# Transposing the first row block's adjacency on TensorE, and two ScalarE copies put later in a block

### What does this kernel compute?

```python
# layer 0: graph attention with scores that are a sum of a row part and a column part
Wh = x @ W;  f1, f2 = Wh @ a1, Wh @ a2
e  = leaky_relu(f1[:, None] + f2[None, :], 0.2) + 0.5 * cv[:, None]
h  = elu(softmax(where(adj > 0, e, -9e15), axis=1) @ Wh)
x  = layernorm(x + h)                       # "x1"
# layer 1: cosine attention over the same adjacency
Qn, Kn = cos_normalize(x @ Wq.T), cos_normalize(x @ Wk.T)
prop = softmax(where(adj > 0, Kn @ Qn.T, -9e15), axis=1) @ x
out  = layernorm(x + 0.5 * prop + 0.5 * x)  # prop is x itself in rows with no neighbour
```

### What was edited?

In block 0 all four chunks are transposed by TensorE, one pair after the other, and the DMA transposes begin with block 1; the reloads of the chunks' quarters wait for TensorE's transposes there. In block 1 the first chunk's transposes are spread over four pairs. The two ScalarE copies of x1 are taken out of the pair-1 step: the one into `v_parts` comes at pair 4 and the one into `x_rows` at pair 6. VectorE's operation on the low part of V, which reads `v_parts`, moves behind the request for the reciprocal root and waits for a new semaphore.

```diff
         def fin_act_x1t(act, f, e):
             act.wait_ge(f.x1t_psum, e + 1)
             nc.scalar.copy(X1T[:, :], E0).then_inc(f.x1t_ready, 1)
+        def fin_act_keep_x1(act, f, e):
             nc.scalar.copy(XN[:, bass.ds(e * SUBS, SUBS), :], Y[:, :, :])
-            nc.scalar.activation(VV[:, 0, ...], Y[:, :, 0:P - 1], ACT.Copy, scale=V_SCALE)
+        def fin_act_keep_v(act, f, e):
+            nc.scalar.activation(VV[:, 0, ...], Y[:, :, 0:P - 1], ACT.Copy, scale=V_SCALE).then_inc(f.v_high, 1)
...
         def fin_dve_normed(dve, f, e, ch):
             ch.step(nc.vector.tensor_reduce(NR[:, 0, :], SQ[:, :, :], AX, ALU.add))
             yield
-            nc.vector.scalar_tensor_tensor(out=VV[:, 1, ...], in0=Y[:, :, 0:P - 1], ...)
-            yield
             ch.wait()
             ch.step(nc.vector.tensor_scalar(NR[:, 0, :], NR[:, 0, :], COS_EPS * COS_EPS, None, ALU.max))
             yield
             ch.wait()
+            root = seeded_rsqrt(...)
+            next(root)
+            yield
+            dve.wait_ge(f.v_high, e + 1)
+            nc.vector.scalar_tensor_tensor(out=VV[:, 1, ...], in0=Y[:, :, 0:P - 1], ...)
+            yield from root
...
-        def pe_pairs(u):
-            return u if u < UC else u - UC
+        def pe_pairs(b, u, first=False):
+            return u if first else UN + (b - 1) * PE_PAIRS + (u if u < UC else u - UC)
...
             # SyncE: DMA transposes
-            for q in TURNED:
-                turn(sp, 0, q)
             sp.wait_ge(shifts_ready, 1)
-            with sp.Fori(1, NB) as b:
+            for q in TURNED:
+                turn(sp, 1, q)
+            with sp.Fori(2, NB) as b:
                 for q in TURNED:
                     sp.wait_ge(w_ready, (b - 1) * UN + (q + 1) * UC)
                     turn(sp, b, q)
...
             def first_edges():                       # GpSimd: loads
-                load_behind_pe(pool, UC, 1, 0, 0)
-                load_next(pool, 1, 1, 1, 1)
-                load_behind_pe(pool, PE_PAIRS, 1, 2, 2)
-                load_next(pool, 1, 1, 3, 3)
-                load_next(pool, 2, 2, 1, 1)
+                for q in range(QC):
+                    load_behind_pe(pool, (q + 1) * UC, 1, q, q)
+                load_next(pool, 1, 2, 1, 1)
...
             # ScalarE, run_block
+                    if u == at(4) and behind > 1:
+                        fin_act_keep_v(act, fin, b - 2)
+                    if u == at(6) and behind > 1:
+                        fin_act_keep_x1(act, fin, b - 2)
...
             def transposes(b, u, first=False, second=False):   # TensorE
                 q = u // UC
                 if u % UC == 0:
                     pe.wait_ge(adj_in[q], 32 * (b + 1))
+                if first and u >= 4:
+                    pe.wait_ge(w_ready, u - 3)
+                if second and u < UC:
+                    pe.wait_ge(w_ready, UN - 3 + u)
...
             AHEAD = {0: (0, 1, 2), 1: (3,), 6: (8,), 7: (9,), 8: (10,), 9: (11,)}
             # TensorE, run_block
-                    for v in AHEAD.get(u, ()):
-                        transposes(b, v)
+                    if behind == 0:
+                        transposes(b, u, True)
+                    else:
+                        for v in (u,) if behind == 1 and u < UC else AHEAD.get(u, ()):
+                            transposes(b, v, False, behind == 1)
```

More of the change, by code:

```diff
@@ L215, in __init__ @@
                 self.x1t_psum = sem(f"x1t_psum{tag}")
+                self.v_high = sem(f"v_high{tag}")
                 self.x1t_ready = sem(f"x1t_ready{tag}")
@@ L230, in __init__ @@
                 self.qk_chain = sem(f"qk_chain{tag}")
+        v_seen = sem("v_seen")
         fin, gen = Finish(""), Finish("_wide")
@@ L252, in fin_act_x1t @@
             nc.scalar.copy(X1T[:, :], E0).then_inc(f.x1t_ready, 1)
+        def fin_act_keep_x1(act, f, e):
             nc.scalar.copy(XN[:, bass.ds(e * SUBS, SUBS), :], Y[:, :, :])
-            nc.scalar.activation(VV[:, 0, bass.ds(e * SUBS, SUBS), 0:P - 1], Y[:, :, 0:P - 1], ACT.Copy, scale=V_SCALE)
+        def fin_act_keep_v(act, f, e):
+            nc.scalar.activation(VV[:, 0, bass.ds(e * SUBS, SUBS), 0:P - 1], Y[:, :, 0:P - 1], ACT.Copy, scale=V_SCALE)\
+                .then_inc(f.v_high, 1)
         def fin_act_squares(act, f, e):
@@ L417, in fin_dve_normed @@
             yield
-            nc.vector.scalar_tensor_tensor(out=VV[:, 1, bass.ds(e * SUBS, SUBS), 0:P - 1], in0=Y[:, :, 0:P - 1],
-                                           scalar=V_SCALE, in1=VV[:, 0, bass.ds(e * SUBS, SUBS), 0:P - 1],
-                                           op0=ALU.mult, op1=ALU.subtract)
-            yield
             ch.wait()
@@ L426, in fin_dve_normed @@
             if f is fin:
-                yield from seeded_rsqrt(dve, ch, NR[:, 0, :], NR[:, 1, :], NR[:, 2, :], f.norm_ready, f.norm_seed, e)
+                root = seeded_rsqrt(dve, ch, NR[:, 0, :], NR[:, 1, :], NR[:, 2, :], f.norm_ready, f.norm_seed, e)
             else:
-                yield from rsqrt(ch, NR[:, 0, :], NR[:, 1, :], NR[:, 2, :])
+                root = rsqrt(ch, NR[:, 0, :], NR[:, 1, :], NR[:, 2, :])
+            next(root)
+            yield
+            dve.wait_ge(f.v_high, e + 1)
+            dve.sem_inc(v_seen, 1)
+            nc.vector.scalar_tensor_tensor(out=VV[:, 1, bass.ds(e * SUBS, SUBS), 0:P - 1], in0=Y[:, :, 0:P - 1],
+                                           scalar=V_SCALE, in1=VV[:, 0, bass.ds(e * SUBS, SUBS), 0:P - 1],
+                                           op0=ALU.mult, op1=ALU.subtract)
+            yield from root
             nc.vector.nop().then_inc(f.inv_ready, 1)
@@ L496, in turns_before @@
         def turns_before(q, turns):
-            return turns + NB if q in TURNED else turns
-        def pe_pairs(u):
-            return u if u < UC else u - UC
+            return turns + NB - 1 if q in TURNED else turns
+        def pe_pairs(b, u, first=False):
+            return u if first else UN + (b - 1) * PE_PAIRS + (u if u < UC else u - UC)
         def load_next(pool, turns, b, k, q):
@@ L622, in edges @@
             def edges(b, behind):
-                load_next(pool, b + 1, b + 1, 3, 3)
-                load_behind_pe(pool, b * PE_PAIRS + UC, b + 1, 0, 0)
+                load_next(pool, b, b + 1, 3, 3)
+                load_behind_pe(pool, pe_pairs(b, 2 * UC), b + 1, 0, 0)
                 if behind > 1:
@@ L628, in edges @@
                 fin_pool_rstd(pool, fin, b - 1)
-                load_next(pool, b + 2, b + 2, 1, 1)
-                load_behind_pe(pool, (b + 1) * PE_PAIRS, b + 1, 2, 2)
+                load_next(pool, b + 1, b + 2, 1, 1)
+                load_behind_pe(pool, pe_pairs(b + 1, 0), b + 1, 2, 2)
             def first_edges():
-                load_behind_pe(pool, UC, 1, 0, 0)
-                load_next(pool, 1, 1, 1, 1)
-                load_behind_pe(pool, PE_PAIRS, 1, 2, 2)
-                load_next(pool, 1, 1, 3, 3)
-                load_next(pool, 2, 2, 1, 1)
+                for q in range(QC):
+                    load_behind_pe(pool, (q + 1) * UC, 1, q, q)
+                load_next(pool, 1, 2, 1, 1)
             def last_edges():
-                load_next(pool, NB - 1, NB - 1, 3, 3)
-                load_behind_pe(pool, (NB - 2) * PE_PAIRS + UC, NB - 1, 0, 0)
+                load_next(pool, NB - 2, NB - 1, 3, 3)
+                load_behind_pe(pool, pe_pairs(NB - 2, 2 * UC), NB - 1, 0, 0)
                 fin_pool_norms(pool, fin, NB - 4)
                 fin_pool_rstd(pool, fin, NB - 3)
[L646 to L650, removed]
+                load_next(pool, NB - 1, *chunk(1))
+                load_behind_pe(pool, pe_pairs(NB - 1, 0), NB - 1, 2, 2)
+                load_next(pool, NB - 1, *chunk(3))
+                load_behind_pe(pool, pe_pairs(NB - 1, 2 * UC), *chunk(0))
                 fin_pool_norms(pool, fin, NB - 3)
                 fin_pool_rstd(pool, fin, NB - 2)
-                load_behind_pe(pool, NB * PE_PAIRS, *chunk(2))
+                load_behind_pe(pool, pe_pairs(NB, 0), *chunk(2))
             pool.wait_ge(consts, 1)
@@ L747, in opening_act @@
             fin_act_squares(act, fin, NB - 2)
+            fin_act_keep_x1(act, fin, NB - 2)
+            fin_act_keep_v(act, fin, NB - 2)
             return flag[0]
@@ L831, in unit @@
                 dve.wait_ge(ratio_ready, g + 1)
-                if u // UC not in TURNED:
-                    dve.wait_ge(t_ready, b * PE_PAIRS + pe_pairs(u) + 1)
+                if first or u // UC not in TURNED:
+                    dve.wait_ge(t_ready, pe_pairs(b, u, first) + 1)
                     edge = AT[:, u % 4, :].bitcast(u8).rearrange("p (i h) -> p h i", h=2)
@@ L837, in unit @@
                     if u % UC == 0:
-                        dve.wait_ge(tb_in[u // UC], TURN_IN * (b + 1))
+                        dve.wait_ge(tb_in[u // UC], TURN_IN * b)
                 if not (first and u < 4):
@@ L945, in opening_pe, with transposes @@
```

(20 more changed lines are left out.)

### What does the profiler show before the change?

One profiled execution on the slowest core, in us unless ns is written; L12 is line 12 of the kernel. 1 busy time (PEld: TensorE's weight loads), 2 busy tenths in 40 slices (PEclk: granted clock), 3 DMA queues, 4 the chain that ended last, 5 costly groups with the idle time before them and its releaser, 6 DMA issues.

```text
span 673.2 us, 12575 instructions
## 1 busy us (share of the span) xinstructions
PE 638.5 (95%) x4162; PEld 441.4 (66%) x4162; DVE 526.8 (78%) x960; ACT 519.9 (77%) x754; POOL 129.7 (19%) x168
## 2 busy tenths in 40 slices
PE   6898998999999999999899999999999999999994
PEld 6588997999999999998354444444444444444442
DVE  4865877879797979797987758887886888868885
ACT  2593747877767677775989879888988889888893
POOL 3120222222221212211413021031020210201000
PEclk9998999999999999999999999999999999999998
DMA  6999899999969697987997999999989989862000
GB/s 146 107 112 118 77 104 87 91 98 100 101 77 101 76 102 83 95 92 90 101 130 91 115 119 109 120 100 114 108 95 116 102 111 106 98 86 51 16 0 32
DMA packets 146370, 63.58 MB, mean 94 GB/s; under 512 B 109088, under 2 KB 146336, under 8 KB 146336
## 3 DMA queue, kind: packets, MB, share of 16 engines
q0 software_dynamic: 34816, 33.56, 57.2%
q1 hardware_dynamic: 111520, 29.60, 27.3%
HBM read 136.53 MB, written 2.10 MB: 206 GB/s over the span
## 4 chain that ended last, share of the span: by engine, by line
PE 60%; DMA 10%; DVE 10%; issue 9%; ACT 7%; SPq 2%; POOL 1%; DVEq 0%; ACTq 0%; POOLq 0%
PE x_banks L968 12%; PE t_banks L1494 7%; PE t_banks L1496 7%; PE t_banks L1495 7%; PE x_banks L1505 7%; PE x_banks L1506 7%; PE x_banks L1504 7%; DMA stage<-in_adj_dram 5%; DMA turned<-stage 4%; DVE work L842 4%; ACT work L700 2%; SPq L487 1%; PE t_banks L953 1%; POOL stage L493 1%; ACT work L1248 1%
## 5 line engine op out<-in xcount | busy, mean ns | idle before, releaser
L968 PE MATMUL x_banks<-wh,work 128*128 128x129 f32 x2048 | 247.7, 278 | 7.5 <-DVE work L842 6.5
L968 PEld LDWEIGHTS x_banks<-wh,work 128*128 128x128 f32 x2048 | 236.4, 192 | 14.0 <-issue 7.2
L493 POOL DMA_DIRECT2D stage<-in_adj_dram x128 | 92.3, 723 | 325.1 <-DMA turned<-stage 282.5
L559 ACT ACTIVATE t_banks<-turned 128x1024 f32<-128x1024 uint8 x128 | 131.5, 1028 | 6.5 <-PE t_banks L552 1.6
L1494 PE MATMUL t_banks<-qk_t 128*128 (+1 forms) x256 | 97.1, 379 | 4.0 <-ACT t_banks L559 2.7
L1495 PE MATMUL t_banks<-qk_t 128*128 (+1 forms) x256 | 97.0, 379 | 0.0
L1496 PE MATMUL t_banks<-qk_t 128*128 (+1 forms) x256 | 97.0, 379 | 0.0
L1504 PE MATMUL x_banks<-work,v_parts 128*128 128x512 f16 x256 | 97.0, 379 | 0.0
L1505 PE MATMUL x_banks<-work,v_parts 128*128 128x512 f16 x256 | 97.0, 379 | 0.0
L1506 PE MATMUL x_banks<-work,v_parts 128*128 128x512 f16 x256 | 97.0, 379 | 0.0
L700 ACT ACTIVATE work<-r_rows,col_factors 128x512 f32 (+1 forms) x128 | 82.2, 722 | 6.0 <-issue 5.6
(11 more groups left out here) (156 smaller groups left out, 635.0 us busy)
## 6 DMA issues: line engine op xcount, KB each, us to landing
stage<-in_adj_dram POOLq DMA_DIRECT2D x128, 256.0 KB, 8.3
turned<-stage SPq DMA_TRANSPOSE x192, 4.6
x_rows<-in_x_dram SPq DMA_DIRECT2D x4, 512.0 KB, 5.3
out_dram<-y SPq DMA_DIRECT2D x7, 256.0 KB, 6.5
out_dram<-h_exp SPq DMA_DIRECT2D x2, 128.0 KB, 1.8
w_ext<-in_L_gnn_W_dram SPq DMA_DIRECT2D x1, 64.0 KB, 1.8
w_raw<-in_L_gnn_Wq_dram SPq DMA_DIRECT2D x1, 64.0 KB, 2.0
w_raw<-in_L_gnn_Wk_dram SPq DMA_DIRECT2D x1, 64.0 KB, 2.0
```

What stands on the lines that cost most here:

```text
L559: return nc.scalar.activation(T[:, slot, :, :], turned(q, v), ACT.Copy, scale=MASK_DROP, bias=-MASK_DROP)
L968: last = nc.tensor.matmul(ACC[:, c, 0:P + 1], WM[:, u % 4, i:i + P], V0[:, jt, :], start=(jt == 0 and c % 2 == 0), stop=(jt == NT - 1), sk ...
```

### How fast was the old version?

| | before |
|---|---|
| time, median of 3 runs | 682.08 us (679.38 to 685.22) |
| the profiled execution's own time | 674.89 us |
| its span in the profile | 673.2 us |
| TensorE matmul busy | 638.5 us (95%) |
| VectorE busy | 526.8 us (78%) |
| ScalarE busy | 519.9 us (77%) |
| chain that ended last, by engine | PE 60%, DMA 10%, DVE 10%, issue 9%, ACT 7% |

### Faster or slower?

Run time went down by 1.4%.

| | kernel before | kernel after |
|---|---|---|
| median beside each other, 4 executions each | 680.73 us (677.94 to 685.22) | 668.97 us (667.92 to 670.41) |
| ratio, 95% interval | 1 | 0.9857 [0.9813, 0.9900] |
| the same again on another chip, 11 and 6 executions | 677.69 us (674.87 to 681.62) | 669.81 us (668.95 to 671.96) |
| ratio, 95% interval | 1 | 0.9879 [0.9843, 0.9916] |
| span in the profile shown | 673.2 us | 666.2 us |

The kernel is faster by 1.2 to 1.4%.

What follows compares the result with a forecast made beforehand. Layer 0 was taken as bound by TensorE's sums, with only short waits to win. Block 0's 3.1, block 2's load wait 1.7 and the copies' 3.2 made 8.0 us, so 674 us, 667 to 681 in 8 of 10 cases.

Steps and rivals of the forecast that it cites:

- The sum of 8.0 us: Whole kernel: 3.1 us from block 0, 1.7 us from block 2's load wait and 3.2 us from the moved copies.
- the time of 674 us: Whole kernel: the forecast time after the 8.0 us gain, 667 to 681 us in 8 of 10 cases.
- the mechanism: Block 0: late DMA transposes make TensorE wait and the clock fall, 4.9 us; less 1.8 us for TensorE's transposes, 3.1 us gained.
- The price of a transpose: Block 0: TensorE transposes eight more pairs at 0.67 us for three, costing 1.8 us.
- The wait for a load in block 2: Block 2: TensorE waits 2.65 us for a chunk's load; loads starting sooner and freer queues win 1.7 us of it.
- The copies: From block 2 on: moving ScalarE's copies (0.62 and 0.53 us) off the chain wins about 3.2 us of at most 4.4.
- the row: Layer 0's later blocks: the copies' gain was to come from TensorE's idle time, 0.73 us in a block.
- The way to the other side: Blocks 1 to 3: late loads and DMA transposes, 4 us waits each, about 686 us; slower by over 1% given 0.07.

### Why the kernel got faster, and where the prediction was right and wrong

The main cause is the change's first part: TensorE transposes all of block 0's adjacency, so that block 0 no longer waits for DMA transposes. With this part alone (the loads and DMA transposes that hang on it included) the kernel took 672.2 us beside 677.4 us before, a ratio of 0.9917 [0.9887, 0.9947]; with the two copies moved and nothing else changed it took 677.0 us, 1.0017 [0.9984, 1.0049]. The whole change is at 0.9879 [0.9843, 0.9916] in the larger set, so some 5 of its 8 us come with block 0's part. The 11.8 us of the first set lean on four executions of the kernel before with a median of 680.7 us; larger sets gave 677.4 and 677.7 us.

That these 5 us are block 0's waits is shown only in part. Block 0 took 39.4, 36.0 and 43.5 us in the three traces with DMA transposes there, and 35.6 us in all five without. But the traced executions of the kernel before (674.9 and 674.3 us) are faster than most, and over blocks 0 to 2 they are only 1.4 and 0.9 us behind the one traced with block 0's part alone. The rest of the 5.2 us lies in executions that no trace shows.

**The sum of 8.0 us came out partly by luck, and the time of 674 us was 5 us too high.** The prediction added up 3.1 us for block 0, 1.7 us for a wait in block 2 and 3.2 us for the copies. Block 0's part alone gave 5.2 us in the medians, and the wait in block 2 gave nothing, so one error made up for the other. The time was too high because the sum was taken off a median of three that was itself 4 to 5 us high; it should have been set against the profiled execution too (674.9 us).

**Block 0: the mechanism was right, the size was taken from one execution.** The prediction read two waits of TensorE, 1.10 and 2.11 us, and the clock's fall behind them, took off 1.8 us for eight more pairs transposed on TensorE, and came to 3.1 us. Between the two profiles block 0 went from 39.35 to 35.57 us, 3.8 us. But those waits have no fixed size: the same DMA transposes cost waits of 0.88 and 0.64 us in another execution and one of 6.57 us in a third, with block 0 in 36.02 and 43.50 us, whereas all five traces with TensorE's transposes have 35.57 or 35.58 us. The times fit this, though they don't show it: those of the kernels with DMA transposes in block 0 spread over 7 to 14 us and those without over 2.5 to 5 us.

**The price of a transpose was right.** The prediction took 0.67 us for three pairs, 1.8 us for eight. In the trace of the kernel after, the four transposes of a pair stand from 40.36 to 40.58 us, 0.22 us, between two groups of sums, so that the eight pairs take 1.8 us. The Trainium skill (TensorE: Matmul & The Clock Gate, Part 4: PE-mode transpose) gives about 275 ns for one 128 x 128 transpose inside a kernel; an estimate that adds this up for the 32 new ones is 8.8 us, more than block 0 gained. This trace does not agree with such a sum: its four transposes start 0.06 us apart.

**The wait for a load in block 2: this step failed.** The prediction counted 1.7 of its 2.65 us as won, since the loads start sooner and block 0's DMA transposes no longer share the queues. They did land sooner: from issue to landing a load took a median of 11.9 us before and 8.5 us after, at 15 to 66 us, as the DMA view shows (kernel before, then after; packets, MB, and the time of the packets as a share of the engines' span; then KB each and median us to landing).

```profile
q0 software_dynamic: 4270, 4.13, 91.3%
q1 hardware_dynamic: 5641, 1.36, 25.4%
...
stage<-in_adj_dram POOLq DMA_DIRECT2D x14, 256.0 KB, 11.9
```

```profile
q0 software_dynamic: 4638, 4.47, 97.5%
q1 hardware_dynamic: 2176, 0.52, 8.1%
...
stage<-in_adj_dram POOLq DMA_DIRECT2D x16, 256.0 KB, 8.5
```

Yet the wait stayed, at 2.76 to 4.31 us in the four traces that have TensorE's transposes and this order of loads, and the clock fell behind it in all four (to between 0.63 and 0.77 over five microseconds); block 2 took 40.3 to 40.9 us where it had taken 37.0 and 35.3. That chunk is queued on GpSimd behind another one, whose place must first be emptied by a DMA transpose of block 2. SyncE began to issue that transpose at 74.61 us, once VectorE was through with half of block 1, as SyncE's timeline shows:

```profile
74.61 2.70 SPq L500 DMA_TRANSPOSE turned<-stage  x2
```

It landed at 89 us among the loads; the chunk's load was issued only then and landed at 105 us. The kernel before has the same order. With the two loads exchanged the wait vanished, block 2 took 34.7 us and the kernel 665.7 us (669.0 and 669.8 us without the exchange, though not timed beside it), and blocks 1 to 3 together were 3.0 us shorter. How much was given back against the kernel before depends on its trace: blocks 1 and 2 together took 71.2 and 74.0 us there, and 72.3 to 73.6 us in the four.

In the kernel after, the reciprocal root that GpSimd computes came late too, behind the same queue: VectorE waited 5.55 us for it in block 2, and the chain that ended last runs through that wait and not through the one for the chunk (VectorE's timeline):

```profile
111.66 0.16 DVE L470 TENSOR_TENSOR small<-small,g_rows 128x4 f32<-128x4 f32 x1 [5.55 <-POOL norms L295]
```

It is not the cause by itself: with the root asked for one step later VectorE's wait was 1.56 us, and block 2 still took 40.9 us.

**The copies: right about the block and the size, wrong about the row.** The prediction said they stand ahead of the copy of the sums on the chain, and that moving them can win at most TensorE's idle time of 0.73 us a block; it counted 3.2 us. The spacing fell from 35.24 to 34.61 us, and layer 0 behind block 2 by 2.2 us; with block 0's part in both kernels, block 1 also went from 33.05 to 32.1 us, and layer 0 as a whole was 3.1 to 3.4 us shorter in the traces. But of 0.63 us a block only 0.12 are idle time (0.73 to 0.61 us). The other 0.51 are busy time, 34.51 to 34.00 us, so small gaps between matmuls had counted as busy. TensorE's timeline has them in two places (kernel before, then after): from the projection ahead of the copy of the sums to the next transposes it is 7.33 us and then 7.08, and four pairs' sums in a row, with the wait behind them, take 8.36 us and then 7.97.

```profile
174.50 1.89 PE L297 MATMUL x_banks<-w_t,x_t 128*128 128x256 f32 x8
...
181.83 0.39 PE L953 MATMUL t_banks<-ident,stage 128*128 128x128 f16 x4
...
188.24 7.69 PE L968 MATMUL x_banks<-wh,work 128*128 128x129 f32 x64
196.60 2.05 PE L968 MATMUL x_banks<-wh,work 128*128 128x129 f32 x16 [0.66 <-DVE work L842]
```

```profile
170.23 1.89 PE L306 MATMUL x_banks<-w_t,x_t 128*128 128x256 f32 x8
...
177.31 0.39 PE L974 MATMUL t_banks<-ident,stage 128*128 128x128 f16 x4
...
183.73 7.36 PE L989 MATMUL x_banks<-wh,work 128*128 128x129 f32 x64
191.70 2.05 PE L989 MATMUL x_banks<-wh,work 128*128 128x129 f32 x16 [0.61 <-DVE work L859]
```

One thing moved with the copies and was not priced in the prediction: VectorE asks for GpSimd's root one step sooner. With that question alone put one step later the spacing is 34.28 us and the kernel takes 667.5 us beside 669.8 us. The blocks are then 0.96 us shorter than before, more than the 0.73 us that the prediction took for the most that can be won.

**The copies without block 0's part won nothing in the median,** although their 2.2 us are in the trace. Two things were found there that can hide them, a wait of 6.57 us in block 0 and one of 3.29 us for GpSimd's root in block 2; which it was over all executions stays open.

**The way to the other side,** that loads and DMA transposes come too late for blocks 1 to 3 and eat the gain, was half there: block 1 had no such wait and took 32.1 us (34.1 and 38.7 us before), block 2 lost 3.2 us between the two profiles, and the later blocks nothing.

### What carries over to other kernels?

A wait for a transfer read from one trace is one draw: take a second trace of the kernel before when the sum rests on it, and hold the profiled execution against the median of the times. When a stage is made faster, look at what is queued in order on the engine that issues the loads: here a load that could have gone waited behind one that could not, and exchanging the two made blocks 1 to 3 shorter by 3 us. And where an engine counts as busy nearly all the time, its idle time is no bound on what can be won: compare how long equal groups of its work take, since small gaps hide in them.

### What did the hardware show that was not expected?

- The DMA transposes of block 0 landed so unevenly that block 0 took 36.0, 39.4 and 43.5 us in three executions; the same sums fed by TensorE's transposes repeat to 0.01 us in five.
- The granted clock is not told by the length of a wait alone. Behind a wait of 2.11 us in block 0 it fell to 0.66, and behind one of 2.76 us before block 2's third chunk to 0.68; behind one of 2.65 us at that same place in the kernel before it stayed at 1.00, as this row of its stretches shows, and the sums there kept their 2.00 us.

```profile
110.00:115.00 5.00, 2.65 (x27) 2.64 (x28) 4.67 (x13) 3.44 (x6) 1.53 (x3) 1.00 0.45 39
```
